# The first heads in another order, the context weights loaded early, and the experts' splits in pieces

## The chip, the cores and the metric

The kernel runs on the eight cores of one Trainium2 chip. Each core works on one half of the tokens of one of four sequences, and the cores exchange nothing. The metric is the device time of one execution in microseconds, which is that of the slowest core. "Same" means within 2% of the kernel before.

A core has TensorE (PE, with its weight loads as PEld), VectorE (DVE), ScalarE (ACT), GpSimd (POOL) and the queue of SyncE (SP), which here issues the transfers. They run their own instruction streams in order and meet at semaphores.

## What is computed

One decoder layer in three stages, each followed by adding its input and a layer norm over 512 features:

```
x = ln(x + attention(x))        # 16 heads, low-rank q (192) and kv (128), rope on 64 of 128
x = ln(x + cross(x, context))   # 16 heads of 32; 48 "main" and 16 "dca" keys, two softmaxes
x = ln(x + experts(x))          # 6 of 8 by gate, 512 -> 256 -> 512 each, and a shared one of 512

# keys and values of the context (64 rows of 256), the part that the change touches:
k_dca, v_dca = split(y[:, -16:] @ Wkv_dca + bkv_dca)
k, v         = y[:, :-16] @ Wk + bk, y[:, :-16] @ Wv + bv
```

Every large product is made in three passes: an operand is rounded to `x_hi`, the rest is `x_lo = x - x_hi`, and the product is `hi*hi + lo*hi + hi*lo` in float32r. So each weight needs a rounding (ACT, sometimes DVE) and a subtraction (POOL or DVE) before PE can use it.

## The kernel before, in words

**Attention** (`attention_phase`). A core has 256 query tokens (two tiles of 128, t = 0 and 1) and 512 keys. After the projections down to the latents come 16 periods, one for each head n. In period n, PE turns the probabilities of head n tile by tile (`turn`, L458), makes the scores of head n+1 behind each (`scores`, L441), weighs the latents (`weigh`, L472), and makes `values` and `output` of the heads before. Even periods hold `q_project` of a later pair of heads, odd ones `k_project`; these and the context's projections share one bank, QK, so each waits until the one before it has been read out. ACT has the exponentials (L725) and the roundings, DVE the row maxima, the normalisation (L965) and the `_lo` parts of what lies in PSUM (`split_k`, L948), POOL the rotations (`turn_q`, L230 to L237), the `_lo` of q (L242) and of the weights (L1153, L1158). The q of a pair goes out through a swap of halves that SP issues as four small transfers (L269).

The order is written out by hand. In the last lines of the tensor block (L571 to L600) `early_fill` issues 5 and 8 matmuls whose result nobody reads, before and behind the first scores. In period 0, `q_project(2)` stands at the end, behind `weigh(0)`; it waits for `k_lo_kept` of pair 1, which DVE writes at the end of its period 0.

The context's projection (`project_ctx`, L507) is made four times, in periods 2, 3, 4 and 5: main keys, dca keys, main values, dca values. ACT copies the first of each two with a mask, and DVE adds the second with the other mask (L995). The weights come in two transfers of 1,024 KB into the buffer `stage`: SP issues the first (L307) behind the swap of pair 1, the second (L316) once PE has done with the first (`kv_done` 2). The bias rows come in by a product of `sel` (which row) and `rows` (their hi and lo parts).

**Cross attention** (`cross_phase`). While it runs, the first two experts' weights are loaded and split; POOL makes three quarters of `gu_lo` (L1674) in one instruction of 128 x 1536 and DVE the last quarter (L1679).

**Experts** (`ffn_phase`). For each of 8 experts (6 routed, the shared one as 2 halves) PE makes `gate_up` (L1793, 48 matmuls) and `down` (L1808, 12). The raw weights, and their hi and lo parts, have two buffers each. SP loads in this order: gate/up of k, then down of k, each once the buffer's old contents are split: gate/up of k waits for `gu_lo` and `gu_lo_rest` of k-2, down of k for `dn_lo` of k-2 (L1768). ACT rounds (L1664, L1687), POOL and DVE subtract (L1674, L1679, L1692). DVE also has the routing (L1963 to L1997), and ACT one exponential for it (L1898), between two of the table loads of its Silu.

## Time and profile before

| | us |
|---|---|
| median of 3 runs (lowest to highest) | 287.12 (286.62 to 296.75) |
| the profiled execution's own time | 287.24 |
| its span on the slowest core, 7 | 285.4 |
| spans of the cores 0 to 7 | 283.7, 280.8, 282.8, 278.9, 283.5, 281.2, 282.8, 285.4 |
| PE busy (share of the span) | 257.3 (90%) |
| DVE, ACT, POOL busy | 204.3 (72%), 166.2 (58%), 144.7 (51%) |

The profile is of one execution, on the slowest core. Its time is 1.84 us above the span. Busy times overlap, and a busy PE may run at half its clock, so the stretches in which PE is idle or its granted clock is below 1.00 are the ones to look for. In the page's forty slices (7.1 us each) PE is at seven tenths or less in the first, the 6th (36 to 43 us), the 11th (71 to 78), the 22nd (150 to 157), the 26th (178 to 186), the 34th (235 to 243) and the last.

### The profile page before, as it was taken

What the parts mean: (1) busy time and instruction counts of PE and PEld (TensorE: products, weight loads), DVE (VectorE), ACT (ScalarE), POOL (GpSimd) and SP (SyncE); (2) the same over time, 40 slices, a digit from 0 to 9 for tenths busy, and PEclk for the clock granted to TensorE, in tenths of its full rate; (3) what the DMA queues carried; (4) which work ended last, traced back from release to release, by engine and by line L of the source; (5) the groups of instructions that cost most, each with busy time, mean ns of one, the idle gap of its engine ahead of it and who ended that gap; (6) DMA issues with size and microseconds to landing.
All of it is one profiled execution on the core that took longest, in us unless ns stands there. A gap on an engine that the chain in (4) does not pass through costs nothing. (4 is left out here: it accounts for less than half of the span.)

```text
span 285.4 us, 4465 instructions; the slowest of 8 cores (278.9 to 285.4 us)
## 1 busy us (share of the span) xinstructions
PE 257.3 (90%) x1528; PEld 214.7 (75%) x1528; DVE 204.3 (72%) x402; ACT 166.2 (58%) x339; POOL 144.7 (51%) x108
## 2 busy tenths in 40 slices
PE   7999949999799999999996889799889996999992
PEld 7988738677478878788775668586779986999892
DVE  2395696866458798989995484589645989895644
ACT  3388865766357768677869533455637474523342
POOL 3065694382184675957656527443322566653520
PEclk9999997999799999999999999869999997999997
DMA  5991472218017130303000506700024775643001
GB/s 120 310 304 70 100 189 59 98 38 243 26 32 229 55 101 8 106 7 107 0 1 2 147 9 173 272 9 0 2 54 120 199 184 187 227 136 103 0 0 73
DMA packets 15538, 29.27 MB, mean 103 GB/s; under 512 B 2726, under 2 KB 5350, under 8 KB 15516
## 3 DMA queue, kind: packets, MB, share of 16 engines
q1 hardware_dynamic: 15516, 28.99, 34.9%
q8 instruction: 12, 0.20, 0.3%
q14 instruction: 10, 0.08, 0.1%
HBM read 26.95 MB, written 0.52 MB: 96 GB/s over the span
## 5 line engine op out<-in xcount | busy, mean ns | idle before, releaser
L1158 POOL TENSOR_TENSOR wvo_lo<-wvo_raw,wvo_hi 128x1280 fp32r<-128x1280 f32 x8 | 23.5, 2936 | 18.0 <-ACT wvo_hi L714 18.0
L1793 PE MATMUL GU<-xT_hi,gu_hi 128*128 128x256 f32 x112 | 29.3, 292 | 2.7 <-issue 2.2
L725 ACT ACTIVATE X<-X,neg_max 128x512 f32<-128x512 f32 x32 | 21.1, 660 | 15.3 <-DVE neg_max L953 14.8
L1674 POOL TENSOR_TENSOR gu_lo<-gu_raw,gu_hi 128x1536 fp32r<-128x1536 f32 (+1 forms) x8 | 25.4, 3172 | 8.5 <-ACT gu_hi L1664 6.3
L1793 PE MATMUL GU<-xT_hi,gu_lo 128*128 128x256 f32 x112 | 29.0, 289 | 0.0
L970 DVE TENSOR_TENSOR pT_lo<-TR,pT_hi 128x512 fp32r<-128x512 f32 x32 | 21.8, 683 | 9.3 <-ACT pT_hi L732 9.1
L1793 PEld LDWEIGHTS GU<-xT_hi,gu_hi 128*128 128x128 f32 x112 | 22.2, 198 | 3.8 <-issue 2.6
L965 DVE TENSOR_SCALAR probs<-X,inv 128x512 f32<-128x512 f32 x32 | 24.0, 751 | 1.2
L2057 POOL TENSOR_TENSOR fh_lo<-h,fh_hi 128x256 fp32r<-128x256 f32 x12 | 9.3, 772 | 28.7 <-DVE fh_hi L1941 28.7
L953 DVE TENSOR_REDUCE neg_max<-X 128x1 f32<-128x512 f32 x32 | 21.8, 681 | 2.9 <-PE X L441 2.9
L458 PE MATMUL TR<-ident,probs 128*128 128x128 f32 x128 | 20.3, 283 | 2.4 <-DVE probs L965 1.3
L1793 PEld LDWEIGHTS GU<-xT_hi,gu_lo 128*128 128x128 f32 x112 | 22.2, 198 | 0.2
L472 PE MATMUL M<-pT_hi,c_hi 128*128 128x256 f32 x64 | 19.2, 300 | 2.4 <-DVE pT_lo L970 2.4
L242 POOL TENSOR_TENSOR q_lo<-q_rot,q_hi 128x512 fp32r<-128x512 f32 x7 | 9.0, 1280 | 23.2 <-ACT q_hi L691 23.2
L732 ACT ACTIVATE pT_hi<-TR 128x512 fp32r<-128x512 f32 x32 | 18.1, 593 | 4.4 <-PE TR L458 4.3
L458 PEld LDWEIGHTS TR<-ident,probs 128*128 128x128 f32 x128 | 15.6, 145 | 6.4 <-issue 2.5
L1692 DVE TENSOR_TENSOR dn_lo<-dn_raw,dn_hi 128x1024 fp32r<-128x1024 f32 x8 | 17.8, 2225 | 2.8 <-ACT dn_hi L1687 2.6
L1153 POOL TENSOR_TENSOR wqk_lo<-wqk_raw,wqk_hi 128x640 fp32r<-128x640 f32 x8 | 12.5, 1564 | 12.9 <-ACT wqk_hi L721 12.9
L1793 PE MATMUL GU<-xT_lo,gu_hi 128*128 128x256 f32 x112 | 18.4, 287 | 0.0
L472 PE MATMUL M<-pT_lo,c_hi 128*128 128x256 f32 x64 | 18.0, 282 | 0.0
L472 PE MATMUL M<-pT_hi,c_lo 128*128 128x256 f32 x64 | 18.0, 282 | 0.0
L1886 ACT ACTIVATE silu<-GU,bias 128x256 f32<-128x256 f32 x16 | 7.4, 473 | 17.1 <-PE GU L1793 17.1
(408 smaller groups left out, 819.2 us busy)
## 6 DMA issues: line engine op xcount, KB each, us to landing
gu_raw<-in_wgu_dram SPq DMA_DIRECT2D x6, 1024.0 KB, 7.9
wvo_raw<-in_wvo_dram SPq DMA_DIRECT2D x8, 640.0 KB, 5.1
dn_raw<-in_wdn_dram SPq DMA_DIRECT2D x6, 512.0 KB, 5.3
wqk_raw<-in_wqk_dram SPq DMA_DIRECT2D x8, 320.0 KB, 6.8
stage<-in_xwkv_dram SPq DMA_DIRECT2D x2, 1024.0 KB, 7.9
stage<-in_xwq_dram SPq DMA_DIRECT2D x1, 1024.0 KB, 6.9
stage<-in_xwo_dram SPq DMA_DIRECT2D x1, 1024.0 KB, 6.9
gu_raw<-in_wsu_dram SPq DMA_DIRECT2D x2, 512.0 KB, 5.5
```

The lines of the kernel that those rows point to most:

```text
L458: mm = pe.transpose(TR[t][:, k * P:(k + 1) * P], probs[:, t, k * P:(k + 1) * P], ident[:, :])
L472: mm = pe.matmul(latent, lhsT, rhs, start=k == 0 and i == 0, stop=k == TT - 1 and i == 2)
L725: act.activation(S[t][:, :], S[t][:, :], ACT.Exp, bias=neg_max[:, n % 2, t:t + 1], scale=1.0, accum_out=total[:, n % 2, t:t + 1]).then_inc ...
L732: act.activation(pT_hi[:, :, t * P:(t + 1) * P], TR[t][:, :].rearrange("p (k q) -> p k q", k=TT), ACT.Copy).then_inc(s["pT_hi_kept"], 1)
L953: dve.tensor_reduce(neg_max[:, n % 2, t:t + 1], S[t][:, :], AX.X, ALU.max, negate=True)\
L965: dve.tensor_scalar(probs[:, t, :], S[t][:, :], inv[:, n % 2, t:t + 1], None, ALU.mult)\
L970: dve.tensor_tensor(pT_lo[:, :, t * P:(t + 1) * P], TR[t][:, :].rearrange("p (k q) -> p k q", k=TT), f32(pT_hi[:, :, t * P:(t + 1) * P]), ...
L1153: pool.tensor_tensor(wqk_lo[:, j % 2, :], wqk_raw[:, j % 2, :], f32(wqk_hi[:, j % 2, :]), ALU.subtract)\
L1158: pool.tensor_tensor(wvo_lo[:, j % 2, :], wvo_raw[:, j % 2, :], f32(wvo_hi[:, j % 2, :]), ALU.subtract)\
L1674: pool.tensor_tensor(gu_lo[:, k % 2, 0:POOL_D, 0:width(k)], gu_raw[:, k % 2, 0:POOL_D, 0:width(k)], f32(gu_hi[:, k % 2, 0:POOL_D, 0:width( ...
L1692: dve.tensor_tensor(dn_lo[:, k % 2, :, :], dn_raw[:, k % 2, :, :], f32(dn_hi[:, k % 2, :, :]), ALU.subtract).then_inc(s["dn_lo"], 1)
L1793: mm = pe.matmul(GU[k % 2 * HT + a][:, u * NQ:(u + 1) * NQ], lhsT, rhs, start=i == 0, stop=i == len(steps) - 1)
```

## The change

Five pieces of text, in the same file:

1. **First heads.** PE makes the scores of head 0 ahead of `q_project(1)`; the 13 filling matmuls are gone. `q_project(2)` goes from the end of period 0 into period 1, and `k_project(2)` to the end of period 1. ACT, DVE and POOL follow (`first_period`): ACT rounds the keys of pair 1 between the two turned tiles, DVE splits them ahead of the normalisation.
2. **Context.** Its projection is made twice (periods 2 and 4), each time of one product for the bias and four for main and dca together, with a `ctxT` whose other columns are zero; the masks, and DVE's two joining instructions, are gone. `sel` is loaded by POOL's queue straight into place. DVE's and ACT's work on the bias rows goes forward, the `_lo` of the rows goes to POOL.
3. **Early loads.** The first 1,024 KB of context weights are issued once x is turned; the values' weights have places of their own (the buffers of `v_wide` and `x1`, in use only later), and are issued ahead of the swap of pair 1.
4. **Experts' start.** ACT rounds the down weights of experts 0 and 1 first, DVE splits them first; the last quarter of expert 2's gate/up is split behind the routing. A Silu on one column loads the table ahead.
5. **Pieces.** POOL's share of `gu_lo` is three instructions of 512 (or 256) columns in place of one of 1536 (or 768).

```diff
@@ -283,39 +284,38 @@
     sp.dma_start(wa_raw[:, DT // 2:, :], wa[:, DT // 2:, :]).then_inc(s["wa_more_loaded"], 16)
-    for u, tiles in enumerate((slice(0, 1), slice(1, 2), slice(2, TT))):
-        load_x(u, tiles)
+    load_x(0, slice(0, 1))
+    load_x(1, slice(1, 2))
+    sp.wait_ge(s["rows_set"], 1)
+    sp.dma_start(rows_raw[0:BIASES, :], dram["xrows"]).then_inc(s["x_loaded2"], 16)
+    load_x(2, slice(2, TT))
...
     sp.dma_start(norm_w[:, :], dram["norm_w"]).then_inc(s["small_loaded"], 16)
-    sp.wait_ge(s["rows_set"], 1)
-    sp.dma_start(rows_raw[0:BIASES, :], dram["xrows"]).then_inc(s["rows_loaded"], 16)
...
     sp.dma_start(tab[:, :, :, :], dram["rope_T"]).then_inc(s["tab_loaded"], 16)
-    for dst, name in ((sel_raw[:, :, :], "sel"), (masks[:, :], "xmasks"), (ctx_in[:, :], "ctx"),
-                      (ln_wb[:, :, :], "xln_wb"), (head_mask[:, :, :], "head_mask"),
-                      (vmask[:, :, :], "vmask")):
+    for dst, name in ((ctx_in[:, :], "ctx"), (ln_wb[:, :, :], "xln_wb"),
+                      (head_mask[:, :, :], "head_mask"), (vmask[:, :, :], "vmask")):
...
     load_vo(0)
-    load_vo(1)
+    wkv = dram["xwkv"].rearrange("(k p) j n -> p k j n", p=P)
+    sp.wait_ge(s["xT_done"], TT)
+    sp.dma_start(xwkv, wkv[:, :, 0:2, :]).then_inc(s["stage_loaded"], 16)
...
     load_qk(3)
-    wkv = dram["xwkv"].rearrange("(k p) j n -> p k j n", p=P)
+    for g in range(2):
+        sp.dma_start(v_in[g], wkv[:, :, 2 + g, :]).then_inc(s["v_loaded"], 16)
+    load_vo(1)
...
     copy_rotated_keys()
-    sp.wait_ge(s["xT_done"], TT)
-    sp.dma_start(xwkv, wkv[:, :, 0:2, :]).then_inc(s["stage_loaded"], 16)
...
         load_vo(j)
-        if j == 3:
-            sp.wait_ge(s["kv_done"], 2)
-            sp.dma_start(xwkv, wkv[:, :, 2:4, :]).then_inc(s["stage_loaded"], 16)
         if j == 4:
-            sp.wait_ge(s["kv_done"], 4)
+            sp.wait_ge(s["kv_done"], 1)
...
@@ -504,19 +499,20 @@
+        pe.wait_ge(s["ctx_kept"], 1)
+        pe.wait_ge(s["rows_kept"], 2)
+        pe.wait_ge(s["sel_loaded"], 16)
         if j == 0:
-            pe.wait_ge(s["ctx_kept"], 1)
-            pe.wait_ge(s["rows_kept"], 2)
-            pe.wait_ge(s["small_made"], 3)
-        pe.wait_ge(s["stage_loaded"], 16 * (j // 2 + 1))
-        if j % 2 == 0:
-            pe.wait_ge(s["k_lo_kept"], 2 * (j // 2 + 3))
+            pe.wait_ge(s["stage_loaded"], 16)
         else:
-            pe.wait_ge(s["q_kept"], j // 2 + 3)
+            pe.wait_ge(s["v_loaded"], 32)
+        pe.wait_ge(s["k_lo_kept"], 2 * (j + 3))
         pe.matmul(QK[:, :], sel[:, QT + j, :], rows[:, :], start=True, stop=False)
-        for k in range(CT):
-            mm = pe.matmul(QK[:, :], ctxT[:, k, :], xwkv[:, k, j % 2, :], start=False, stop=k == CT - 1)
+        for g in range(2):
+            weights = v_in[g] if j else xwkv[:, :, g, :]
+            for k in range(CT):
+                mm = pe.matmul(QK[:, :], ctxT[:, g, k, :], weights[:, k, :], start=False,
+                               stop=g == 1 and k == CT - 1)
...
@@ -550,21 +545,22 @@
                 k_project(1)
-        if n == 0:
-            weigh(0)
-        if 0 <= n - 1 - KV_PERIOD < 4:
-            project_ctx(n - 1 - KV_PERIOD)
+        if n == 1:
+            q_project(2)
+        if n in KV_PERIODS:
+            project_ctx(KV_PERIODS.index(n))
         if n >= 2:
...
         after_ctx(n)
-        if n % 2 == 0 and n // 2 + 2 < PAIRS:
+        if n and n % 2 == 0 and n // 2 + 2 < PAIRS:
             q_project(n // 2 + 2)
-        if n % 2 == 1 and n // 2 + 2 < PAIRS:
+        if n > 1 and n % 2 == 1 and n // 2 + 2 < PAIRS:
             k_project(n // 2 + 2)
-        if n:
-            weigh(n)
+        weigh(n)
+        if n == 1:
+            k_project(2)
@@ -582,18 +578,15 @@
     q_project_first(0)
-    q_project_first(1)
     pe.wait_ge(s["abT_lo_kept"], 3)
...
     turn_rotated_keys()
+    q_project_first(1)
     seed(1)
+    for t in range(QT):
+        scores(0, t)
     q_project(1)
     turn_ctx()
-    early_fill(S[0], START_FILL)
-    for t in range(QT):
-        scores(0, t)
-    pe.wait_ge(s["ctx_kept"], 1)
-    early_fill(M, FIRST_FILL)
     for n in range(H):
@@ -745,6 +738,20 @@
+    def first_period():
+        keep_turned(0, 0)
+        keep_k(1)
+        keep_turned(0, 1)
+        act.wait_ge(s["seeded"], QT)
+        split_vo(0, 0)
+        softmax(1, 0)
+        split_q(1)
+        split_vo(0, 1)
+        softmax(1, 1)
+        keep_latent(0)
+        split_qk(3)
@@ -753,29 +760,25 @@
             softmax(n + 1, 0)
-        if n in (KV_PERIOD + 1, KV_PERIOD + 3):
-            i = (n - 1 - KV_PERIOD) // 2
-            act.wait_ge(s["kv_done"], 2 * i + 1)
-            act.activation((k_sel, v_sel)[i][:, :], QK[:, :], ACT.Copy, scale=masks[:, 0:1])\
-               .then_inc(s["kv_masked"], 1)
-        if n:
-            keep_values(n - 1)
-        else:
-            split_qk(3)
+        if n == 1:
+            keep_q(2)
+        if n in KV_PERIODS:
+            i = KV_PERIODS.index(n)
+            act.wait_ge(s["kv_done"], i + 1)
+            act.activation((k_sel, v_sel)[i][:, :], QK[:, :], ACT.Copy).then_inc(s["kv_kept"], 1)
+        keep_values(n - 1)
...
             softmax(n + 1, 1)
-        if n == 0:
-            keep_k(1)
-            keep_latent(0)
...
             keep_q(j)
-        if n % 2 == 1 and j < PAIRS:
+        if n > 1 and n % 2 == 1 and j < PAIRS:
             keep_k(j)
-        if n:
-            keep_latent(n)
+        keep_latent(n)
+        if n == 1:
+            keep_k(2)
...
@@ -835,33 +840,29 @@
     act.activation(warm[:, 1:2], eps_a[:, 0:1], ACT.Exp)
-    act.wait_ge(s["scaled"], QT + TT)
-    act.activation(c_hi[:, :, :], qc[:, :, QR:QR + KVR], ACT.Copy).then_inc(s["c_split"], 1)
     keep_k_first(0)
...
     split_q_first(0)
+    act.wait_ge(s["scaled"], QT + TT)
+    act.activation(c_hi[:, :, :], qc[:, :, QR:QR + KVR], ACT.Copy).then_inc(s["c_split"], 1)
     keep_q_first()
...
     keep_k_first(1)
-    keep_q(1)
-    act.wait_ge(s["turned_ctx"], 1)
-    for c in range(2):
-        op = act.activation(ctxT[:, :, c * KEYS:(c + 1) * KEYS],
-                            M[:, 0:CT * KEYS].rearrange("p (k n) -> p k n", n=KEYS), ACT.Copy)
-    op.then_inc(s["ctx_kept"], 1)
     softmax(0, 0)
...
     softmax(0, 1)
+    keep_q(1)
+    act.wait_ge(s["turned_ctx"], 1)
+    act.wait_ge(s["rows_set"], 3)
+    for c in range(2):
+        for g, (o, e) in enumerate(((0, MAIN), (MAIN, KEYS))):
+            op = act.activation(ctxT[:, g, :, c * KEYS + o:c * KEYS + e],
+                                M[:, 0:CT * KEYS].rearrange("p (k n) -> p k n", n=KEYS)[:, :, o:e], ACT.Copy)
+    op.then_inc(s["ctx_kept"], 1)
     split_qk(2)
-    act.wait_ge(s["seeded"], QT)
-    for part in range(2):
-        split_vo(0, part)
-    act.wait_ge(s["centred"], 2)
-    act.activation(rows[:, :], rows_raw[:, :], ACT.Copy).then_inc(s["rows_kept"], 1)
-    act.wait_ge(s["context_loaded"], 96)
-    act.activation(sel[:, :, :], sel_raw[:, :, :], ACT.Copy).then_inc(s["rows_kept"], 1)
-    for n in range(H):
+    first_period()
+    for n in range(1, H):
         period(n)
@@ -986,14 +987,8 @@
             row_max(n + 1, 1)
-        if n in (KV_PERIOD + 2, KV_PERIOD + 4):
-            i = (n - 1 - KV_PERIOD) // 2
-            of = (k_sel, v_sel)[i]
-            dve.wait_ge(s["kv_masked"], i + 1)
-            dve.wait_ge(s["kv_done"], 2 * i + 2)
-            dve.scalar_tensor_tensor(out=of[:, :], in0=QK[:, :], scalar=masks[:, 1:2], in1=of[:, :],
-                                     op0=ALU.mult, op1=ALU.add).then_inc(s["kv_joined"], 1)
+        if n == 0:
+            split_k(1)
...
@@ -1161,9 +1151,16 @@
     pool.memset(q_first[:, 1, :], 0.0).then_inc(s["rows_set"], 1)
+    pool.memset(ctxT[:, :, :, :], 0.0).then_inc(s["rows_set"], 1)
+    pool.dma_start(sel[:, :, :], dram["sel"]).then_inc(s["sel_loaded"], 16)
...
     turn_k()
+    pool.wait_ge(s["k_rot"], 1)
+    pool.wait_ge(s["rows_kept"], 1)
+    pool.tensor_tensor(rows[LOW:LOW + BIASES, :], rows_raw[0:BIASES, :], f32(rows[0:BIASES, :]), ALU.subtract)\
+        .then_inc(s["rows_kept"], 1)
+    pool.wait_ge(s["rows_kept"], 2)
...
@@ -1671,8 +1668,10 @@
 pool.wait_ge(s["gu_hi"], k + 1)
-pool.tensor_tensor(gu_lo[:, k % 2, 0:POOL_D, 0:width(k)], gu_raw[:, k % 2, 0:POOL_D, 0:width(k)],
-                   f32(gu_hi[:, k % 2, 0:POOL_D, 0:width(k)]), ALU.subtract).then_inc(s["gu_lo"], 1)
+for d in range(POOL_D):
+    op = pool.tensor_tensor(gu_lo[:, k % 2, d, 0:width(k)], gu_raw[:, k % 2, d, 0:width(k)],
+                            f32(gu_hi[:, k % 2, d, 0:width(k)]), ALU.subtract)
+op.then_inc(s["gu_lo"], 1)
...
@@ -1886,17 +1886,18 @@
+    experts["split_dn_hi"](act, 0)
+    experts["split_dn_hi"](act, 1)
     act.wait_ge(experts["small_loaded"], 64)
+    act.activation(warm[:, :], bias[:, 0, 0, 0:1], ACT.Silu)
     hidden(0, 0)
...
     hidden(0, 1)
-    experts["split_dn_hi"](act, 0)
     experts["split_gu_hi"](act, 2)
...
     act.activation(w[:, :, :], gate[:, :, :], ACT.Exp).then_inc(s["routed"], 1)
-    experts["split_dn_hi"](act, 1)
     for k in range(1, N_EXP):
@@ -1952,11 +1953,11 @@
     dve.wait_ge(experts["small_loaded"], 64)
+    experts["split_gu_rest"](dve, 1)
+    experts["split_dn"](dve, 0)
     hidden(0, 0)
-    experts["split_gu_rest"](dve, 1)
+    experts["split_dn"](dve, 1)
     hidden(0, 1)
-    experts["split_dn"](dve, 0)
-    experts["split_gu_rest"](dve, 2)
...
@@ -2004,7 +2005,7 @@
                .then_inc(s["bd_split"], 1)
-        if k and k + 2 < N_EXP:
+        if k + 2 < N_EXP:
             experts["split_gu_rest"](dve, k + 2)
...
@@ -2132,10 +2133,11 @@
-    sel = np.zeros((2 * LOW, QT + BIASES - 1, P))
-    for i, j in enumerate([0] * QT + list(range(1, BIASES))):
-sel[[j, LOW + j], i] = 1
-    masks = {"sel": sel, "xmasks": np.stack([main, ~main], axis=1), "head_mask": head.transpose(1, 0, 2), "vmask": cols}
+    sel = np.zeros((2 * LOW, ROWS, P))
+    for i, (j, k) in enumerate([(0, 0)] * QT + [(1, 2), (3, 4), (5, 5)]):
+sel[[j, LOW + j], i] += main
+sel[[k, LOW + k], i] += ~main
+    masks = {"sel": sel, "head_mask": head.transpose(1, 0, 2), "vmask": cols}
```

On PE, the end of period 0 and the start of period 1 (`TR<-ident,probs` is `turn`, `X<-k_hi,q_hi` the scores, `M<-pT_hi,c_hi` is `weigh`, `QK<-qaT_hi,wqk_hi` is `q_project`). Before:

```order
L472 MATMUL M<-pT_hi,c_lo 128x256
L409 MATMUL QK<-qaT_hi,wqk_hi 128x256
L409 MATMUL QK<-qaT_lo,wqk_hi 128x256
L409 MATMUL QK<-qaT_hi,wqk_lo 128x256
...
L458 MATMUL TR<-ident,probs 128x128 x4
L441 MATMUL X<-k_hi,q_hi 128x512
L441 MATMUL X<-k_lo,q_hi 128x512
```

and in the changed kernel:

```order
L467 MATMUL M<-pT_hi,c_lo 128x256
L453 MATMUL TR<-ident,probs 128x128 x4
L436 MATMUL X<-k_hi,q_hi 128x512
L436 MATMUL X<-k_lo,q_hi 128x512
...
L404 MATMUL QK<-qaT_hi,wqk_hi 128x256
L404 MATMUL QK<-qaT_lo,wqk_hi 128x256
L404 MATMUL QK<-qaT_hi,wqk_lo 128x256
...
L478 MATMUL TR<-ol_hi,wvo_hi 128x256
```

The ten matmuls of `q_project(2)` stood between the weighing and the next turn, and now stand behind the scores of head 2.

The queue of SP from the last of the small loads, before:

```order
L298 DMA vmask<-in_vmask_dram 128x256
L258 DMA wvo_raw<-in_wvo_dram 128x1280 x2
L253 DMA wqk_raw<-in_wqk_dram 128x640 x2
L269 DMA q_swap<-q_raw 32x256 x4
L281 DMA k_hi<-k_hi 64x512 x2
L281 DMA k_lo<-k_lo 64x512 x2
L307 DMA stage<-in_xwkv_dram 128x2x1024
...
L258 DMA wvo_raw<-in_wvo_dram 128x1280
...
L316 DMA stage<-in_xwkv_dram 128x2x1024
```

and in the changed kernel:

```order
L299 DMA vmask<-in_vmask_dram 128x256
L259 DMA wvo_raw<-in_wvo_dram 128x1280
L303 DMA stage<-in_xwkv_dram 128x2x1024
L254 DMA wqk_raw<-in_wqk_dram 128x640 x2
L307 DMA v_wide<-in_xwkv_dram 128x2x512
L307 DMA x<-in_xwkv_dram 128x2x512
L259 DMA wvo_raw<-in_wvo_dram 128x1280
L270 DMA q_swap<-q_raw 32x256 x4
L282 DMA k_hi<-k_hi 64x512 x2
```

All of the context's weights now stand ahead of the first `q_swap`; the second load of `stage`, far behind it before, has become those of `v_wide` and `x`.

ACT at the start of the experts (`w` is the routing's exponential), before:

```order
L1886 ACT_TABLE_LOAD
L1886 ACTIVATE silu<-GU,bias 128x256
L1892 ACTIVATE gateT<-X,bg 8x256
L1886 ACTIVATE silu<-GU,bias 128x256
L1687 ACTIVATE dn_hi<-dn_raw 128x1024
L1664 ACTIVATE gu_hi<-gu_raw 128x2048
L1898 ACT_TABLE_LOAD
L1898 ACTIVATE w<-gate 128x16
L1687 ACTIVATE dn_hi<-dn_raw 128x1024
L1886 ACT_TABLE_LOAD
```

and in the changed kernel:

```order
L1686 ACTIVATE dn_hi<-dn_raw 128x1024 x2
L1892 ACT_TABLE_LOAD
L1892 ACTIVATE fwarm<-bias 128x1
L1886 ACTIVATE silu<-GU,bias 128x256
L1895 ACTIVATE gateT<-X,bg 8x256
L1886 ACTIVATE silu<-GU,bias 128x256
L1661 ACTIVATE gu_hi<-gu_raw 128x2048
L1900 ACT_TABLE_LOAD
L1900 ACTIVATE w<-gate 128x16
L1886 ACT_TABLE_LOAD
L1886 ACTIVATE silu<-GU,bias 128x256 x2
```

Both down splits have moved ahead of the first Silu.

## Rows read from the trace of the kernel before

**Rows 1.** Stages of core 7: start:end, length, engines' busy us, PEclk, DMA share, GB/s

```profile
43.94:50.35 6.41, 6.30 (x33) 5.44 (x33) 3.90 (x9) 4.01 (x10) 3.13 (x3) 0.78 0.36 88
50.35:60.12 9.77, 9.77 (x51) 7.21 (x52) 7.37 (x15) 7.44 (x15) 4.11 (x3) 1.00 0.14 56
...
68.58:81.96 13.38, 11.45 (x52) 7.88 (x51) 6.52 (x13) 7.18 (x15) 3.37 (x2) 0.87 0.22 70
...
98.09:105.27 7.18, 6.58 (x40) 5.25 (x39) 6.37 (x13) 3.96 (x10) 7.10 (x5) 1.00 0.38 110
50.35:90.42 40.07, 38.13 (x186) 27.64 (x187) 26.93 (x51) 23.25 (x49) 20.16 (x13) 0.96 0.34 98
210.73:285.40 74.67, 67.01 (x463) 62.21 (x463) 52.43 (x86) 32.89 (x43) 30.55 (x23) 0.96 0.41 123
```

**Rows 2.** Timeline of PE, first heads: start, us, instruction, idle before

```profile
28.85 0.39 PE L441 MATMUL X<-k_hi,q_hi 128*128 128x512 f32 x1
...
37.91 0.38 PE L472 MATMUL M<-pT_hi,c_hi 128*128 128x256 f32 x1 [1.79 <-DVE pT_lo L970]
...
41.81 0.36 PE L409 MATMUL QK<-qaT_hi,wqk_hi 128*128 128x256 f32 x1 [2.21 <-DVE k_lo L948]
```

**Rows 3.** Timeline of ACT, POOL and DVE, first heads

```profile
44.05 0.60 ACT L663 ACTIVATE q_raw<-QK 128x512 f32<-128x512 f32 x1 [3.09 <-PE QK L409]
...
36.17 1.54 POOL L1153 TENSOR_TENSOR wqk_lo<-wqk_raw,wqk_hi 128x640 fp32r<-128x640 f32 x1
37.66 1.29 POOL L242 TENSOR_TENSOR q_lo<-q_rot,q_hi 128x512 fp32r<-128x512 f32 x1
...
48.42 1.29 POOL L232 TENSOR_TENSOR q_swap<-q_swap,tab 128x512 f32<-128x512 f32 x1 [2.42 <-DMA q_swap<-q_raw]
...
38.59 0.75 DVE L965 TENSOR_SCALAR probs<-X,inv 128x512 f32<-128x512 f32 x1
```

**Rows 4.** Timeline of PE: two of the context's four projections

```profile
62.89 1.98 PE L519 MATMUL QK<-stage,ctxT 128*128 128x512 f32 x4
64.31 0.80 PE L493 MATMUL Y<-wvo_hi,o_hi 128*128 128x512 f32 x1
...
72.93 0.49 PE L517 MATMUL QK<-rows,sel 64*128 64x512 f32 x1 [1.93 <-DMA stage<-in_xwkv_dram]
73.35 3.08 PE L519 MATMUL QK<-stage,ctxT 128*128 128x512 f32 x4
```

**Rows 5.** Chain of waits, experts: start, us, what

```profile
219.57 1.78 DVE dn_lo L1692
...
221.83 8.65 DMA gu_raw<-in_wgu_dram
...
237.78 7.48 PE GU L1793 x48
...
248.05 5.74 PE GU L1793 x48
```

**Rows 6.** Timeline of DVE, then POOL: cross attention and experts

```profile
181.19 1.56 DVE L1570 TENSOR_TENSOR xdev<-xdevT,xdev 16x256 fp32r<-16x256 f32 x1 [1.47 <-ACT xdev L1483]
...
233.40 3.67 DVE L1692 TENSOR_TENSOR dn_lo<-dn_raw,dn_hi 128x1024 fp32r<-128x1024 f32 x1 [1.00 <-ACT dn_hi L1687]
237.00 0.68 DVE L1679 TENSOR_TENSOR gu_lo<-gu_raw,gu_hi 128x512 fp32r<-128x512 f32 x1
...
179.02 3.45 POOL L1674 TENSOR_TENSOR gu_lo<-gu_raw,gu_hi 128x1536 fp32r<-128x1536 f32 x1 [2.16 <-DVE gu_hi L1670]
```

**Rows 7.** Stage of core 7 while the weights load

```profile
20.00:24.00 4.00, 3.56 (x22) 2.72 (x22) 3.30 (x9) 3.30 (x6) 2.71 (x3) 1.00 0.66 255
```

**Rows 8.** Core 3, the fastest: two stages, and PE ahead of expert 3

```profile
49.72:86.42 36.70, 36.47 (x186) 26.93 (x187) 26.91 (x51) 23.24 (x49) 21.35 (x14) 1.00 0.39 124
206.33:278.90 72.57, 65.53 (x463) 60.72 (x463) 54.32 (x86) 32.89 (x43) 30.52 (x23) 0.99 0.37 126
...
232.78 0.36 PE L1793 MATMUL GU<-xT_hi,gu_hi 128*128 128x256 f32 x1 [1.62 <-issue]
```

61 lines of the change are left out of this document (28 added, 33 removed).

## The prediction

> **What bounds the kernel now.** I read the cores first, then the stages, then the waits of PE in each stage that runs long. The profiled execution took 287.24 us, and the median of the three runs is 287.12, so a sum made against the one stands for the other. The span ends at 285.4 us [rows 1]; what lies around it, 1.84, I leave as it is. PE is busy for 90% of the span, so time can only come from stretches in which it idles or runs at its lower clock. Four stretches stand out.
>
> - First heads. PE has three gaps between 28.85 and 43.94 us; the last two are 1.79 us (DVE's part of the probabilities) and 2.21 us, for `k_lo` of the second pair, which keeps `q_project(2)` and with it period 1 back [rows 2]. After them the clock falls: 0.78 in the next 6.41 us [rows 1].
> - Period 4 of the attention (68.58 to 81.96) takes 13.38 us, its like, period 2, 9.77 [rows 1]. PE waits 1.93 us for the second half of the context weights, and the products behind the wait take 3.08 us in place of 1.98, at the lower clock [rows 4].
> - Cross attention: a DVE instruction of 16 x 256 takes 1.56 us while POOL works on one of 3.45 us from 179.02 on [rows 6].
> - Experts: the stage takes 74.67 us on core 7 [rows 1] and 72.57 on core 3 [rows 8]. The chain goes back from PE's start at 237.78 to the 8.65 us transfer of expert 3's gate/up weights, issued at 221.83, and from there to `dn_lo` of expert 0, finished at 221.35 (219.57 + 1.78): the load was queued behind that of the down weights, which waited for it [rows 5]. What PE itself waits for last is DVE's quarter of `gu_lo`, 237.00 to 237.68, late since `dn_lo` before it took 3.67 us [rows 6]. The first 48 matmuls then take 7.48 us, later ones 5.74 [rows 5].
>
> **The change, part by part.** Times are those of core 7.
>
> *First heads, 3.6 us less.* Ahead of the first scores now stand one projection of ten matmuls and five fills less. What ends last before them is DVE's `q_lo` of head 0, at about 26.3 by DVE's instructions in a row, so they start 2.5 us ahead of 28.85 [rows 2]. Less of this is left further on: the bank of the first turned tile is free only when ACT has read `q_project(1)` out of it, now behind both exponentials, at about 31.1, so the first turn gains 1.4. `weigh(0)` comes at 35.8 instead of 37.91 [rows 2]. The next turn needs only head 1's probabilities. They were ready at 39.34 [rows 3] and PE got there at 43.94; I put them at 38.5. The scores of head 2 then wait for `q_lo` of pair 1. From ACT's copy of q to POOL's `q_swap` there are 48.42 - 44.65 = 3.8 us, in which SP issues four transfers and they land; behind it come two instructions of 1.29, one of 1.54 and the `q_lo` of 1.29 [rows 3]: 31.1 + 3.8 + 1.3 + 1.3 + 1.5 + 1.3 = 40.3. From there PE's own work is two scores, a turn, `q_project(2)`, values, weighing and `k_project(2)`, 6.4 us: period 2 starts at 46.7 in place of 50.35. The 13 filling matmuls are worth nothing by themselves: they filled waits. `q_project(2)` costs the same where it stands now. The rows' `_lo` on POOL (about 1.3) stands where POOL waited for `c_hi`, and ACT's and DVE's bias work lies in gaps before 18 us; if that cover goes, up to 1 us. SP's new wait ahead of two loads is over at 14.3 us, and what is queued behind it is not used before 32.
>
> *Context, 3.4 us less in periods 2 to 5.* These took 40.07 us. The wait and the low clock go: 13.38 - 9.77 = 3.6 [rows 1]. Each of the two projections now has 1.42 us more (62.89 to 64.31 [rows 4]), so periods 2 and 4 take 9.77 + 1.42 = 11.19. Periods 3 and 5 lose theirs, but cannot fall below an odd period without one, 7.18 [rows 1], where DVE's chain holds PE. Together 36.7. DVE's two joining instructions lie beside PE. On core 3, which had almost no wait, the four periods took 36.70 [rows 8]: there this term is about nothing.
>
> The early weights are 2.1 MB that the queue now moves before the first swap. At 255 GB/s, the rate of 20 to 24 us [rows 7], with that stretch and the next ones given to them, they end at about 30 us, just ahead of the swap at 31.
>
> *Cross attention, 1.0 us less.* The DVE instruction ran from 181.19 to 182.75, and POOL's from 179.02 to 182.47 [rows 6]. In pieces POOL lets go at about 181.4, and DVE is done at 181.8. The Trainium skill says in "SBUF — State Buffer", section "Who interferes with whom", that a DVE instruction with both inputs in SBUF and a GpSimd instruction that reads SBUF exclude each other, the later one for as long as the earlier runs; by that rule, the trace agrees. Were these spans chance, this term would be 0 and the sum 1 us higher.
>
> *Experts, 3.8 us less.* ACT's `dn_hi` of expert 0 and DVE's `dn_lo` now come in the first 3 us of the stage. `dn_lo` is done at about 213.4 in place of 221.35, and the load of expert 3 goes out at 214. Behind 1.2 MB already under way and 0.5 ahead of it, it lands at 222 to 226 instead of 230.5. Its splits are then over by 232, and PE comes for them at 235.4: no wait, no low clock. The stage takes 70.9, which is core 3's 72.57 less its wait of 1.62 [rows 8]. Expert 2's last quarter now stands behind the routing, at 225.5 to 227.2, against 226.9 when PE wants it: at most 0.4 us, taken as nothing. Three pieces cost POOL some 0.3 us more per expert, in slack of 4 us.
>
> *Sum:* 285.4 - 3.6 - 3.4 - 1.0 - 3.8 = 273.6, and with 1.84 around the span 275.4. The other cores come to nearly the same, since those that lose less to the weights lose more in the first heads. The slowest of eight counts, though, and the first heads still have idle stretches (about 1.5, 1.3 and 1.2 us between 34 and 40.3). One spell at the lower clock there costs what it cost before, 1.6 us (6.41 us at 0.78, against 4.8 without it). I add it: **277 us**.
>
> The Trainium skill ("TensorE: Matmul & The Clock Gate", section "Why this matters for your kernels") advises against idle gaps between bursts of matmuls, and so speaks against taking out the fills. By it the first heads would not gain 3.6 us but lose some of it again. The rows show a fall of the clock behind 2 us gaps with the fills in place.
>
> **The rivals.**
>
> *The swap queues behind the early loads (0.14).* If the queue moves at 200 rather than 255 to 300 GB/s, as with all cores loading it might, it ends near 35 us, and the scores of head 2 come 4 us later; the term of the first heads is gone: 281. For it speaks that the swap's chain has no slack at 40.3; against it, the measured 255 GB/s [rows 7].
>
> *The experts' wait stays (0.08).* If expert 3's load lands where it did, or POOL's pieces and DVE's instructions take turns until 236, the 3.8 us stay: 281.
>
> *Low clock through the first heads (0.08).* Without the fills PE is busy about half of 30 to 40 us. If the clock is at 1.2 GHz from 31 to 47, the 11 us of matmuls there take 22, of which the gaps take up 4: 7 us more, 284, no change by measure.
>
> *Slower (0.04).* The same mechanism, but lasting: nothing refills the pipe and PE is at half clock on into periods 2 and 3, where it has no gaps, so every microsecond of such time costs half of itself. It decides from about 20 us of low clock beyond the forecast (+10, 287); at 34 us of it, 294. Against it: the lowest of the stages of core 7 is 0.78, over 6.41 us [rows 1].
>
> *It does what it says, and the sum is right* has the rest, 0.66.
>
> **How the numbers follow.** A measurement here tells 2% from no change, 5.7 us: faster ends at 281.4. The forecast's own case spans 273.5 to 280 by its bounds (no clock spell and the DVE hand-overs a little shorter; or two spells and 1 us of lost cover). The two cases at 281 stretch the range to 283. Faster 0.80 (0.66 and two thirds of the 0.22 at 281), same 0.16, slower 0.04.
>
> **What would show it.** In the new profile: period 2's first turn near 46.7 us and no PE wait for `k_lo` before 42; periods 2 to 5 alternating 11.2 and 7.2 us, without a wait for the context weights; the load of expert 3 issued within 4 us of the stage's start and no wait of PE before its `gate_up`; `xdev` under 0.9 us; the experts' stage under 71.5 us. I am wrong if the swap of pair 1 lands after 36 us, if the clock is below 0.8 over more than 8 us in the first heads, or if POOL's three pieces together with what they wait for take over 7 us.

## The result, and the profile after

| | before | after |
|---|---|---|
| median, us (lowest to highest, runs) | 288.33 (286.62 to 296.75, 4) | 277.61 (277.17 to 294.39, 4) |
| the profiled execution, us | 287.24 | 277.98 |
| its span, slowest core | 285.4, core 7 | 276.2, core 0 |

The ratio is 0.968, with a 95% interval from 0.964 to 0.973. Some executions of any of these kernels run slower, with a lower granted clock on all cores of a die; the highest times are of this kind, and the ratios leave them out. The forecast was 277 us, in a range from 273 to 283. Its total holds, but it is made of one term that was much too large and several that were somewhat too small.

The stages first. These are the windows of core 0, the slowest after the change (start and end, length, busy time of the five engines, granted clock of PE, DMA share, GB/s):

```profile
28.04:50.58 22.54, 18.29 (x89) 14.64 (x90) 15.22 (x28) 14.59 (x35) 14.95 (x12) 0.85 0.26 76
50.58:62.04 11.46, 11.46 (x55) 7.93 (x54) 7.59 (x15) 7.80 (x15) 5.92 (x4) 1.00 0.29 94
62.04:68.18 6.14, 6.14 (x41) 5.44 (x39) 5.02 (x10) 4.32 (x10) 6.06 (x5) 1.00 0.47 136
68.18:79.62 11.44, 11.44 (x56) 7.92 (x55) 6.51 (x13) 7.07 (x15) 3.46 (x3) 1.00 0.07 26
79.62:86.25 6.63, 6.45 (x41) 5.27 (x39) 5.82 (x12) 3.96 (x10) 6.55 (x5) 1.00 0.50 131
50.58:86.25 35.67, 35.49 (x186) 26.55 (x184) 24.94 (x49) 23.16 (x49) 22.00 (x14) 1.00 0.29 86
86.25:205.50 119.25, 108.23 (x620) 85.92 (x621) 93.82 (x201) 78.05 (x175) 68.56 (x49) 0.99 0.23 68
205.50:276.20 70.70, 65.27 (x463) 60.78 (x463) 51.01 (x86) 33.50 (x44) 36.34 (x35) 0.99 0.40 130
```

The first row is the rest of the first heads, from the first scores to period 2; its clock is 0.85. Periods 2 to 5 follow one by one and then together: PE is idle for 0.18 us of 35.67, where core 7 took 40.07 before [rows 1] and core 3 36.70 [rows 8]. The last row is the experts' stage, 70.70 in place of 74.67 [rows 1].

| us | predicted | core 0 of after |
|---|---|---|
| period 2 starts at | 46.7 | 50.58 |
| periods 2 to 5 | 36.7 | 35.67 |
| period 6 to the experts | 119.3 | 119.25 |
| experts' stage | 70.9 | 70.70 |
| around the span | 1.84 | 1.78 |
| one spell at the lower clock | 1.6 | in the first row |
| sum | 277 | 278.0 |

So the first heads are the question. PE's timeline there (start, length, engine, line, what it does, and in brackets the idle time ahead with what ended it), core 0 of after:

```profile
28.04 0.50 PE L436 MATMUL X<-k_hi,q_hi 128*128 128x512 f32 x1 [1.68 <-DVE q_lo L914]
33.71 0.63 PE L453 MATMUL TR<-ident,probs 128*128 128x128 f32 x4 [0.66 <-ACT q_raw L656]
38.36 0.39 PE L467 MATMUL M<-pT_hi,c_hi 128*128 128x256 f32 x1 [1.51 <-DVE pT_lo L971]
41.25 0.66 PE L453 MATMUL TR<-ident,probs 128*128 128x128 f32 x4 [1.20 <-DVE probs L966]
42.80 0.80 PE L436 MATMUL X<-k_hi,q_hi 128*128 128x512 f32 x1 [0.89 <-POOL q_lo L243]
```

The waits of 1.51, 1.20 and 0.89 us are the idle stretches that the prediction named. The first one, 1.68 us ahead of the first scores, it did not have. What PE waited for, with what POOL and ACT did beside it:

```profile
24.35 0.72 DVE L910 TENSOR_TENSOR q_rot<-q_cos,q_swap 128x256 f32<-128x256 f32 x1
26.54 1.44 DVE L914 TENSOR_TENSOR q_lo<-q_rot,q_hi 128x256 fp32r<-128x256 f32 x1
23.51 1.28 POOL L1161 TENSOR_TENSOR rows<-rows_raw,rows 6x512 fp32r<-6x512 f32 x1
26.45 1.26 POOL L1166 TENSOR_TENSOR c_lo<-qc,c_hi 128x512 fp32r<-128x512 f32 x1 [1.66 <-ACT c_hi L847]
25.70 0.62 ACT L847 ACTIVATE c_hi<-qc 128x512 fp32r<-128x512 f32 x1
```

`q_lo` took 1.44 us, and was over 0.27 us behind POOL's `c_lo`, which had started just ahead of it. `q_rot` took 0.72, and was over 0.28 us behind POOL's `rows`, the instruction that the change has moved to POOL. The same two instructions before, on core 7:

```profile
23.96 0.43 DVE L909 TENSOR_TENSOR q_rot<-q_cos,q_swap 128x256 f32<-128x256 f32 x1
26.43 0.43 DVE L913 TENSOR_TENSOR q_lo<-q_rot,q_hi 128x256 fp32r<-128x256 f32 x1
```

Both took 0.43, with POOL idle beside `q_lo`, from 25.80 to 27.28, and beside `q_rot`, up to 24.53. The change rounds `c_hi` three ACT instructions later, and so pushes `c_lo` under `q_lo`. Then the clock, in four us from 28 (core 0, and core 4, one of the two on which it stayed up):

```profile
28.00:32.00 4.00, 3.96 (x12) 3.05 (x13) 2.25 (x5) 2.65 (x7) 2.74 (x4) 0.60 0.41 166
28.00:32.00 4.00, 3.53 (x18) 2.75 (x18) 2.89 (x6) 2.92 (x9) 2.74 (x4) 1.00 0.42 165
```

PE looks busier on core 0 (3.96 of 4.00), with 12 matmuls where core 4 has 18. The clock was at 1.00 there on all eight cores before. Now it falls, to 1.2 from 2.4 GHz, on six of eight.

Further on the profile shows what was forecast. Cross attention, PE's wait for `xdev` and DVE's instruction on core 0; the experts' stage, which starts at 205.50, SP's issues, DVE's and POOL's splits, and from the page's chain the products of experts 2 and 3:

```profile
178.41 0.59 DVE L1567 TENSOR_TENSOR xdev<-xdevT,xdev 16x256 fp32r<-16x256 f32 x1 [1.46 <-ACT xdev L1480]
179.06 0.39 PE L1349 MATMUL X<-xbk,xdev 96*128 96x256 f32 x1 [0.87 <-DVE xdev L1567]
```

```profile
206.78 1.22 DVE L1691 TENSOR_TENSOR dn_lo<-dn_raw,dn_hi 128x1024 fp32r<-128x1024 f32 x1
208.49 0.42 SPq L1765 DMA_DIRECT2D gu_raw<-in_wgu_dram  x1
223.47 5.23 POOL L1672 TENSOR_TENSOR gu_lo<-gu_raw,gu_hi 128x512 fp32r<-128x512 f32 x3
```

```profile
221.79 5.74 PE GU L1793 x48
230.33 5.74 PE GU L1793 x48
```

`dn_lo` of expert 0 is done 2.5 us into the stage, expert 3's load goes out 3.0 us in, its splits are over at 228.7, and PE comes at 230.33: 48 matmuls in 5.74 us where they took 7.48 [rows 5].

### The profile page after: what moved, and what is told of

The parts are those of the page before. It is cut to its first block and busy times, and to the rows that moved or that the text cites. A ratio compares the mean times of both kernels' runs of the same rounds, so it can differ in the third digit from the quotient of the medians.

```text
span 276.2 us, 4448 instructions; the slowest of 8 cores (272.2 to 276.2 us)
## 1 busy us (share of the span) xinstructions
PE 250.0 (91%) x1513; PEld 208.9 (76%) x1513; DVE 200.7 (73%) x399; ACT 166.3 (60%) x341; POOL 154.0 (56%) x127
## 5 line engine op out<-in xcount | busy, mean ns | idle before, releaser
L1672 POOL TENSOR_TENSOR gu_lo<-gu_raw,gu_hi 128x512 fp32r<-128x512 f32 (+1 forms) x24 | 31.4, 1335 | 7.5 <-ACT gu_hi L1661 5.4
L1793 PE MATMUL GU<-xT_hi,gu_hi 128*128 128x256 f32 x112 | 28.2, 284 | 0.5 <-PEq L1218 0.5
L1793 PE MATMUL GU<-xT_hi,gu_lo 128*128 128x256 f32 x112 | 28.0, 282 | 0.0
L1793 PEld LDWEIGHTS GU<-xT_hi,gu_hi 128*128 128x128 f32 x112 | 21.4, 191 | 1.2 <-ACT xT_hi L1511 0.9
L1793 PEld LDWEIGHTS GU<-xT_hi,gu_lo 128*128 128x128 f32 x112 | 21.4, 191 | 0.3
L1886 ACT ACTIVATE silu<-GU,bias 128x256 f32<-128x256 f32 x16 | 7.6, 474 | 21.6 <-PE GU L1793 21.5
L436 PE MATMUL X<-k_hi,q_hi 128*128 128x512 f32 x32 | 16.0, 501 | 2.6 <-DVE q_lo L914 1.7
```

The source lines that it names most:

```text
L436: mm = pe.matmul(S[t][:, :], lhsT, rhs, start=i == 0, stop=i == 2)
L1672: op = pool.tensor_tensor(gu_lo[:, k % 2, d, 0:width(k)], gu_raw[:, k % 2, d, 0:width(k)], f32(gu_hi[:, k % 2, d, 0:width(k)]), ALU.subtract)
L1793: mm = pe.matmul(GU[k % 2 * HT + a][:, u * NQ:(u + 1) * NQ], lhsT, rhs, start=i == 0, stop=i == len(steps) - 1)
```

## Experiments

The single parts first, each put alone into the kernel before, all on one chip. Their edits are hunks of the change.

**Pieces alone** (part 5).

```diff
-        pool.tensor_tensor(gu_lo[:, k % 2, 0:POOL_D, 0:width(k)], ...)
+        for d in range(POOL_D):
+            op = pool.tensor_tensor(gu_lo[:, k % 2, d, 0:width(k)], ...)
```

> The kernel before with POOL's three instructions in place of one as its only edit. If DVE's 16 x 256 instruction in the cross attention was long because POOL's long instruction was running, it falls from 1.53 to about 0.6 us on every core, PE's wait behind it from 1.85 to 0.9, and the stretch between the attention's period 6 and the experts' first product loses 1 us, up to 2 where the clock then no longer falls; the load of expert 3 is still issued 11 us into the experts' stage and PE still waits there: 1 to 2 us faster than before, ratio 0.993 to 0.997. The rival, that the pieces also free DVE for the down weights in the experts' stage and so end the wait there by themselves, gives 4 to 5 us, ratio 0.984.

Measured: 286.59 us, ratio 0.9948 (0.9907 to 0.9989). `xdev` takes 0.58 or 0.59 us on all eight cores, period 6 to the experts 117.8 to 119.0 us (119.9 to 120.3 before). In the experts' stage PE still waits for expert 3, 0.25 to 2.3 us, now for POOL's last piece. So the cross attention's term is the pieces', and the experts' wait is not ended by them.

**Experts' order alone** (part 4).

```diff
+            experts["split_dn_hi"](act, 0)
+            experts["split_dn_hi"](act, 1)
...
+            experts["split_gu_rest"](dve, 1)
+            experts["split_dn"](dve, 0)
             hidden(0, 0)
-            experts["split_gu_rest"](dve, 1)
+            experts["split_dn"](dve, 1)
             hidden(0, 1)
-            experts["split_dn"](dve, 0)
-            experts["split_gu_rest"](dve, 2)
```

> The kernel before with the experts' new order of splits alone. Theory: the order alone brings the load of expert 3 forward, from 11 us into the stage to 4, and PE's wait before its products goes; the stage loses 2 us on every core and 3.8 on those whose clock fell behind the wait, ratio 0.987 to 0.993. Rival: without the pieces DVE's splits are held up by POOL's long instructions, a wait of 1 us or more stays, and the gain is under 1.5 us, ratio above 0.995.

Measured: 287.76 us, ratio 0.9953 (0.9903 to 1.0003). By time alone this is the rival's number, above 0.995, with an interval that reaches into the theory's range; the trace tells the two apart. On core 4, and on core 2 in the middle of the stage:

```profile
211.33:276.61 65.28, 65.28 (x463) 60.80 (x463) 51.45 (x80) 31.71 (x41) 30.31 (x22) 1.00 0.40 133
225.00:245.00 20.00, 20.00 (x128) 18.90 (x127) 17.64 (x30) 10.06 (x13) 10.89 (x8) 0.81 0.42 148
```

On core 4 PE is busy for all of the 65.28 us from the first product to the last, without one wait, just as after the whole change; before it was 67.1 on the best cores. The load of expert 3 goes out 2.75 us behind that of expert 2, in place of 10.9. On cores 0 to 3 the same stage took 68.4 to 69.9 us, though PE has no wait there either: the clock was 0.81 for 20 us and more. This fall came without a gap. It is not the order's: on the same chip the pieces alone have 0.81 in this stage on all eight cores, and take 68.3 to 70.4 us. It hid the gain in the time. The order alone removes the wait; the rival, that it needs the pieces, falls.

**Both**, without the attention's edits:

> The kernel before with the experts' order and the pieces, without the edits of the attention. If the two are separate their gains add up: 1 to 2 us from the cross attention and 2 to 3.8 from the experts, together 4.8, ratio 0.983. If the pieces are what makes the order work, it is more than the sum of the two single ones by 1 us or more. With the attention's edits alone it should add up to the 0.968 of the whole change; a gap of over 1 us would mean that the parts overlap.

Measured: 286.34 us, 2.0 below the kernel before by the medians, and not the 4.8 expected; there is no ratio. PE has no wait for expert 3, and the same fall of the clock is in the profile (66.9 us of products on cores 4 to 7, 69.2 on cores 0 to 3). The trace shows both parts, the time not their sum.

**Attention's edits alone** (parts 1 to 3).

> The kernel with the first heads', the context's and the loads' edits, without those of the experts. By the two traces the attention's period 6 starts 4.2 us earlier on the slowest core (86.25 in place of 90.42), so 4 us faster, ratio 0.986, if the parts add up. By the prediction's own terms it would be 7.0 us, ratio 0.976. In the stretch up to 32 us the clock is at its lower level on six cores of eight, as with all parts together; if it isn't, the fall there is chance.

Measured: 283.94 us, ratio 0.9873 (0.9783 to 0.9963): about the 4 us that the trace gave, not the 7.0 of the prediction's terms. The three single ratios multiply to 0.978, the whole change is at 0.968. By medians this run and the one with both experts' parts give 4.4 and 2.0 us, and the whole change 9 to 11. The expectation had called a gap of over 1 us a sign that the parts overlap; the intervals of half a per cent and more and the 0.81 spells on that chip can hide as much, and the gap is not resolved. `xdev` is at 1.53 us again on all cores, and PE's clock falls between 28 and 32 us on three cores, not on the six of the change.

Now the first heads, in four kernels made from the change, on another chip.

**`c_hi` early.**

```diff
+            act.wait_ge(s["scaled"], QT + TT)
+            act.activation(c_hi[:, :, :], qc[:, :, QR:QR + KVR], ACT.Copy).then_inc(s["c_split"], 1)
             keep_k_first(0)
             keep_rotated_keys(0)
             split_q_first(0)
-            act.wait_ge(s["scaled"], QT + TT)
-            act.activation(c_hi[:, :, :], qc[:, :, QR:QR + KVR], ACT.Copy).then_inc(s["c_split"], 1)
```

> The whole change, with ACT's rounding of c (c_hi) back ahead of the first keys, as in the kernel before. Theory: DVE's q_lo of head 0 took 1.45 us in place of 0.43 only since POOL's c_lo, which waits for c_hi, ran beside it; with c_hi early, c_lo is over before, q_lo takes 0.43, the first scores start 1.0 us earlier relative to the seeding matmuls, PE's wait ahead of them falls from 1.68 to 0.7 us, and the clock stays at 1.00 from 28 to 32 us on all cores. Period 2 then starts 2 to 3 us earlier than with the change as it is (46.7 to 47.7 on the slowest core), and the time is 275 us, ratio 0.955 to 0.962. Rival: the clock falls since the fills are gone; then q_lo is short, but the clock still is about 0.57 there, and the gain is 1 us or less, ratio 0.965.

DVE, POOL and PE of core 0, and the clock of cores 0 and 4 (28 to 32, then core 4 from 40):

```profile
26.18 0.43 DVE L914 TENSOR_TENSOR q_lo<-q_rot,q_hi 128x256 fp32r<-128x256 f32 x1
24.88 1.27 POOL L1166 TENSOR_TENSOR c_lo<-qc,c_hi 128x512 fp32r<-128x512 f32 x1 [0.45 <-DVE q_rot L910]
26.66 0.51 PE L436 MATMUL X<-k_hi,q_hi 128*128 128x512 f32 x1 [0.68 <-DVE q_lo L914]
```

```profile
28.00:32.00 4.00, 3.34 (x21) 2.69 (x20) 3.87 (x8) 3.58 (x12) 2.83 (x4) 1.00 0.40 156
28.00:32.00 4.00, 3.34 (x21) 2.67 (x20) 3.87 (x8) 3.51 (x13) 2.84 (x4) 1.00 0.60 204
40.00:44.00 4.00, 2.67 (x8) 2.24 (x9) 2.69 (x5) 2.11 (x6) 4.00 (x3) 0.59 0.29 82
```

As the theory has it: `c_lo` is over at 26.15, `q_lo` takes 0.43, the wait is 0.68, and the clock is 1.00 from 28 to 32 us on all eight cores. What `c_lo` runs beside now, DVE's two `k_lo`, is as short as before: 0.68 and 0.69 us on core 7. The time is 276.10 us, ratio 0.9617 (0.9548 to 0.9685), at the edge of what was expected, and the slowest core starts period 2 at 50.47 us, not at 46.7 to 47.7, since the clock now falls later, between 40 and 44 us, on four cores.

**Five fills back, ahead of the first scores.**

```diff
             seed(1)
+            for _ in range(5):
+                pe.matmul(S[0][:, :], ident_r[:, :], cT_hi[:, :], start=True, stop=True)
             for t in range(QT):
                 scores(0, t)
```

> The whole change, with the five filling matmuls back ahead of the first scores. The rival of the two: the wait of 1.68 us ahead of the first scores is what the clock fell behind, and filled it no longer falls. Then the first scores start at the same time, the clock is 1.00 from 28 to 32 us on all cores, period 2 starts at 47.7 us on the cores that now have 49.7, ratio 0.962. If the clock falls because of the low activity over the whole stretch from 24 to 32 us, or later behind the other waits, five matmuls change nothing: ratio 0.968 as with the change.

DVE's `q_lo` is as long as in the change (1.46), and the fills stand in the wait; core 4:

```profile
26.68 1.38 PE L587 MATMUL X<-cT_hi,ident_r 128*128 128x512 f32 x5
28.55 0.50 PE L436 MATMUL X<-k_hi,q_hi 128*128 128x512 f32 x1 [0.49 <-DVE q_lo L916]
```

```profile
28.00:32.00 4.00, 3.51 (x19) 2.74 (x18) 2.90 (x6) 2.89 (x7) 2.97 (x5) 1.00 0.79 221
40.00:44.00 4.00, 2.81 (x12) 2.17 (x13) 2.96 (x6) 2.49 (x6) 4.00 (x3) 0.76 0.28 82
```

The clock is 1.00 from 28 to 32 on all cores here too, and here too it falls from 40 on four of them. 277.04 us, ratio 0.9644 (0.9597 to 0.9690): between the two expectations, and not told from the change by time. On the same chip the kernel of `late_values` below, with no fills and the same long `q_lo`, has the fall at 28 to 32 us on three of eight cores, so the eight cores of this run alone are thin evidence.

**Both.**

> The whole change with both: c_hi early and the five fills ahead of the first scores. If q_lo is the cause, this equals c_hi_back, less up to 0.4 us for fills that don't fit in a wait of 0.7 us (they take 1.1). If only the fills hold the clock, this is as fills_back, and 1.0 us ahead of it for the earlier scores. Ratio 0.955 to 0.962 by both theories; slower than 0.965 would speak against both.

275.91 us, ratio 0.9610 (0.9559 to 0.9660), like `c_hi` alone. The clock is 1.00 up to 40 us on all cores, and falls behind it on four.

**The values' weights loaded where they were** (buffers of their own, but late).

```diff
-            for g in range(2):
-                sp.dma_start(v_in[g], wkv[:, :, 2 + g, :]).then_inc(s["v_loaded"], 16)
             load_vo(1)
...
                 load_vo(j)
+                if j == 3:
+                    for g in range(2):
+                        sp.dma_start(v_in[g], wkv[:, :, 2 + g, :]).then_inc(s["v_loaded"], 16)
```

> The whole change, with the two loads of the values' context weights back in their old place in SP's queue (behind the weights of pair 3, about 63 us), but still into buffers of their own. If the early issue is what took PE's wait in period 4 away, the wait is back, 1 to 2.5 us, and behind it a lower clock on some cores: period 4 takes 12.5 to 14 us in place of 11.45, and the kernel is 1.5 to 3 us slower than the change, ratio 0.974 to 0.979. If the buffers of their own are enough, period 4 stays at 11.45 and the ratio is 0.968. If the early loads cost something in the first heads (the swap of pair 1 behind them), the swap's chain, 3.8 us in the change, gets shorter and period 2 starts earlier.

Core 1, PE, and SP's issue of the first half; period 4 as a window; and for comparison PE's product with the same weights in the change (`after`, core 1):

```profile
72.43 0.76 PE L511 MATMUL QK<-rows,sel 64*128 64x512 f32 x1 [3.22 <-DMA x<-in_xwkv_dram]
73.12 3.78 PE L515 MATMUL QK<-v_wide,ctxT 128*128 128x512 f32 x4
62.85 0.43 SPq L317 DMA_DIRECT2D v_wide<-in_xwkv_dram  x1
```

```profile
66.78:84.61 17.83, 14.61 (x57) 9.13 (x55) 6.52 (x13) 7.10 (x15) 3.48 (x3) 0.81 0.25 84
```

```profile
70.23 1.98 PE L514 MATMUL QK<-v_wide,ctxT 128*128 128x512 f32 x4
```

282.49 us, ratio 0.9846 (0.9784 to 0.9908), 5 us slower than the change, more than the 1.5 to 3 expected. A wait of 3.22 us is followed by a lower clock (four matmuls in 3.78 us in place of 1.98), so period 4 costs 17.83 us in place of 11.45. The eight cores have waits of 1.8 to 3.4 us there, the clock falls behind it on all of them, and period 4 takes 15.0 to 18.0 us. It is the early issue that took the wait away, and here a gap costs twice: once itself, once in the clock behind it. On no core does period 2 start earlier relative to the first scores than the 19.7 us of the change: the early loads cost the first heads nothing.

Last, four kernels on a third chip.

**Three waits filled**, with `c_hi` early: `hold` is the matmul of the fills above, five into `M` ahead of `weigh(0)`, four into `TR[1]` ahead of the turn of period 1, four into `S[0]` behind it.

```diff
+                    if n == 1 and t == 0:
+                        hold(TR[1], 4)
                     turn(n, t)
+                    if n == 1 and t == 0:
+                        hold(S[0], 4)
...
+                if n == 0:
+                    pe.wait_ge(s["ctx_kept"], 1)
+                    hold(M, 5)
                 weigh(n)
```

> The whole change with c_hi early, and with thirteen filling matmuls in the three waits that PE still has between 34 and 43 us: five ahead of weigh(0) (a wait of 1.5 us), four ahead of the turn of period 1 (1.2 us) and four behind it, ahead of the scores of head 2 (0.85 us). In c_hi_back the clock fell to 0.57 to 0.66 between 40 and 44 us on four cores of eight and their period 2 began at 47.9 to 50.5 us, that of the others at 46.4 to 47.1. If the fall comes of these waits, it is gone on all eight, period 2 starts at 46.4 to 47.2 everywhere, and the kernel is 1 to 3 us faster than with c_hi alone (ratio to it 0.990 to 0.996). If the fall comes of something else, the fills change nothing or cost up to 0.5 us, since the three waits end at DVE and POOL and not at PE.

> The change with c_hi early once more, to stand beside the others on one chip. Against the change itself 1 to 1.5 us faster (276.1 against 277.6 in earlier runs), if the earlier gain was no chance.

> The whole change as it is, for the comparison of the others on one chip: ratio to before 0.968 as in its first timing, within half a per cent.

| on one chip | median, us | ratio to before (95%) |
|---|---|---|
| the change again | 278.03 | 0.9687 (0.9649 to 0.9725) |
| `c_hi` early, again | 276.86 | 0.9639 (0.9594 to 0.9684) |
| three waits filled | 276.39 | 0.9630 (0.9591 to 0.9669) |

The change comes out as in its first timing, as expected. `c_hi` early is 1.2 us below it, within the 1 to 1.5 expected, though the two intervals overlap.

With the waits filled the clock is 1.00 from 28 to 52 us on all eight cores. Core 3 of it from 40:

```profile
40.00:44.00 4.00, 4.00 (x22) 2.96 (x21) 3.62 (x7) 2.83 (x7) 4.00 (x3) 1.00 0.25 82
```

Where period 2 starts, by core, each row one profiled execution (the fills and `c_hi` early on the second chip, the last row on the third); "a" marks a granted clock below 0.90 from 28 to 32 us, "b" one from 40 to 48:

| core | 0 | 1 | 2 | 3 | 4 | 5 | 6 | 7 |
|---|---|---|---|---|---|---|---|---|
| before | 53.50 b | 51.09 b | 50.80 b | 49.72 | 49.92 | 50.65 b | 52.08 b | 50.35 b |
| the change | 50.58 ab | 49.84 a | 49.67 a | 49.97 a | 47.73 | 50.10 a | 46.85 | 49.68 a |
| `c_hi` early | 46.39 | 46.97 | 48.39 b | 48.12 b | 50.47 b | 46.52 | 47.88 b | 47.07 |
| five fills | 47.66 | 49.66 b | 47.41 | 50.17 b | 49.81 b | 47.53 | 47.77 | 49.74 b |
| waits filled | 46.64 | 46.87 | 46.76 | 47.29 | 46.37 | 47.32 | 47.30 | 47.29 |

Every core now starts period 2 within 1 us of the others. On the same chip the slowest core starts it at 50.00 us with the change and at 49.40 with `c_hi` early. In time the fills bring 0.5 us over `c_hi` alone, which these runs do not tell from nothing, and not the 1 to 3 expected: that chip had few cores with a fall to begin with (two of eight), and the slowest cores are slow by something later (a clock of 0.94 from 145 to 175 us on cores 3, 6 and 7). For the same reason the step from two cores to none does not show by itself that the fills did it; over both chips it is 14 of 32 cores without these fills and 0 of 8 with them.

**The change without the pieces.**

> The whole change, with POOL's share of gu_lo in one instruction again. DVE's 16 x 256 instruction in the cross attention is back at 1.53 us on every core, PE's wait behind it at 1.85, and with the lower clock that follows the stretch from period 6 to the experts takes 120.0 us in place of 118.1 to 119.3; the experts' stage stays at 65.28 from its first product to its last, since there the order does the work. So 1 to 2 us slower than the change, ratio to before 0.972 to 0.975. Rival: the pieces also carry the experts' stage, which then has a PE wait again and is over 66 us.

279.70 us, ratio 0.9743 (0.9702 to 0.9785), 1.7 above the change. DVE beside POOL on core 0, and PE's wait:

```profile
172.40 3.45 POOL L1671 TENSOR_TENSOR gu_lo<-gu_raw,gu_hi 128x1536 fp32r<-128x1536 f32 x1 [2.23 <-DVE gu_hi L1667]
174.47 1.66 DVE L1567 TENSOR_TENSOR xdev<-xdevT,xdev 16x256 fp32r<-16x256 f32 x1 [1.46 <-ACT xdev L1480]
176.18 0.39 PE L1349 MATMUL X<-xbk,xdev 96*128 96x256 f32 x1 [1.94 <-DVE xdev L1567]
```

`xdev` starts while POOL is at it and is over 0.28 us behind POOL. Period 6 to the experts takes 119.4 to 121.1 us, with pieces 118.1 to 119.4. The products of the experts take the same with and without the pieces (65.3 to 66.9 us), and PE has no wait in them.

This stretch has the clearest reading of the clock. In the four profiles without pieces (before, this one, the order alone, attention alone) PE waits 1.8 to 2.4 us for `xdev`, and within 3 us behind it the clock falls to the lower level on 32 of 32 cores. In the ten profiles with pieces the wait is 0.87 to 1.3 us, and it falls on 8 of 80.

## Why the prediction was right or wrong

**First heads, 3.6 us less: wrong.** Core 7's period 2 starts 0.7 us earlier (49.68), the median of the cores about 1. The step that failed is the first one, "what ends last before them is DVE's `q_lo` of head 0, at about 26.3 by DVE's instructions in a row": the row was right, its durations were not. On core 7 of the change:

```profile
24.45 0.71 DVE L910 TENSOR_TENSOR q_rot<-q_cos,q_swap 128x256 f32<-128x256 f32 x1
26.64 1.45 DVE L914 TENSOR_TENSOR q_lo<-q_rot,q_hi 128x256 fp32r<-128x256 f32 x1
28.14 0.50 PE L436 MATMUL X<-k_hi,q_hi 128*128 128x512 f32 x1 [1.68 <-DVE q_lo L914]
```

For `q_lo` I took 0.43 us from the trace before, where POOL was idle, without asking what the later `c_hi` puts under it. It took 1.45. This is the exclusion that I had used for `xdev` one stage further on (the Trainium skill, "SBUF — State Buffer", section "Who interferes with whom"), and [rows 6] shows. `q_rot` has the same fault in small: it took 0.71 in place of 0.43 beside the `_lo` of the rows on POOL, which I had called free, and 0.70 to 0.73 on every core of the ten profiles with the attention's edits. So the first scores start at 28.14 in place of the forecast's 26.3 to 26.4: roughly 1.0 us is of `q_lo`, 0.3 of `q_rot`, and 0.6 is that core 7 was later from the start in this execution (ACT's first `rms` at 14.73, before at 14.09, the earliest of the eight cores). That part is not of the change, as the median of the eight cores hardly moved: 14.8 before, 14.9 after.

The other half came behind the first scores. Period 2 starts 21.55 us behind them on core 7, where the forecast has about 20.3 and cores with a steady clock have 19.7. So one fall of the clock is in it, and the chain itself is 0.6 us shorter than forecast. The two small errors cancel: `c_hi` early brings `q_lo` back to 0.43, and on the four cores whose clock stays up period 2 starts at 46.4 to 47.1 us, around the 46.7 of the forecast. On core 6 of the change, with a clock of 1.00 but the long `q_lo`, the scores of head 2 start at 40.47 (forecast 40.3) and period 2 6.4 us later, at 46.85; that core had its input early (`rms` at 13.64).

**"The 13 filling matmuls are worth nothing by themselves": not borne out.** Over five profiles of kernels with the long `q_lo` and no fills (the change twice, without pieces, late values, attention alone) the clock fell between 28 and 32 us on 19 of 40 cores, over the five with `c_hi` early, the fills or both on none of 40. One fall costs 1.3 to 1.9 us: with one, period 2 starts 21.0 to 21.6 us behind the first scores, without 19.7. That is the size of the 1.6 that I added for one spell; it was likelier, and earlier, than I had it. But the fills are only one way: with `c_hi` early the wait is short, the clock stays up without them, and five fills on top bring nothing that the time shows (275.91 against 276.10). Only the first five of the 13 were put back, on eight cores; the other eight were not tried in their old place, and in the kernel before, where they stood, the clock fell between 40 and 48 us on six cores. The Trainium skill ("TensorE: Matmul & The Clock Gate", section "Why this matters for your kernels") advises against idle gaps between bursts of matmuls. The trace agrees that gaps cost clock, and differs in the size: the section names longer gaps than these, and here the clock fell behind 1.68 us on 19 of 40 cores, behind 0.68 on none.

**Context, 3.4 us less: mechanism right, size too small.** 40.07 became 35.67, 4.4 less. Periods 2 and 4 are at 11.46 (forecast 11.19), but 3 and 5 at 6.14 and 6.63: the floor of 7.18 was taken from a later period of the attention and does not hold for these two. In that later period, 7.18 us long in the change too, PE waits for DVE; in periods 3 and 5, behind the long periods 2 and 4, it has no such wait:

```profile
98.46 0.36 PE L478 MATMUL TR<-ol_hi,wvo_hi 128*128 128x256 f32 x1 [0.37 <-DVE pT_lo L971]
```

The wait is 0.4 of the 1.0 us between them; the rest is open. Some of the gain is given back at once: period 6 takes 8.04 us on core 7 in place of 7.67, with waits for DVE that it did not have. So core 3, for which I had "about nothing", gained 1.0 too. That the early loads end ahead of the swap holds: from the end of ACT's copy to POOL's `q_swap` it is 3.8 us on core 7, as before.

**Cross attention, 1.0 us less: right.** `xdev` is at 0.58 to 0.60 us on all eight cores, PE's wait at 0.87 on core 0 in place of 1.85 on core 7; without the pieces both are back. In the whole stretch, from period 6 to the experts, core 7 gained 2.0 us (120.31 to 118.30), twice the term: the clock, which fell behind the wait on all eight cores before, falls there on one.

**Experts, 3.8 us less: right.** 70.70 against 70.9, and the order alone takes PE's wait away, as forecast. Expert 2's last quarter starts 14.8 us into the stage, as forecast. POOL's three pieces take 3.9 us (3.45 in one), and 5.2 where DVE works beside them, more than the 0.3 I gave them; the splits of expert 3 were over 1.6 us ahead of PE, not 3.4.

**The rivals.** The swap behind the early loads, and the experts' wait that stays, did not come. The low clock in the first heads did, in small: core 7 had 0.68 from 28 to 32 us and 0.52 from 32 to 40. By my own mark, below 0.8 over more than 8 us, it was there on that core, but not on the other seven. It cost core 7 no more than a short fall cost the others (21.55 us from the first scores to period 2 against 21.2 to 21.5), since PE had waits to spend there. The total is near 277 because on core 0 context and clock allowance together gave back 2.6 of the 3.9 us that the first heads missed; that is luck, not a confirmed sum.

## What to carry to other kernels

When an instruction moves on one engine, look at what it releases on another and what that will then run beside: `c_hi` went back by three ACT instructions and tripled a DVE instruction on the critical path. Matmuls that fill a wait may be worth something, even if nobody reads them, and a shorter wait is worth more: read the granted clock behind each wait, on every core, before calling them worth nothing. And check each single part by its stage in the trace, where it shows in tenths of a us, as the time of the slowest of eight cores shows it only through whatever the clock does.

## What was not expected of the hardware

- PE's clock was at 0.81 for 20 us with PE busy in all of it (core 2 of the experts' order alone, above); core 3 beside it had the same 0.81, and so had cores 0 and 1, while cores 4 and 5 stayed at 1.00 from the first product to the last, and cores 6 and 7 were at 0.96. On the third chip most cores were at 0.96 to 0.98 over these products, and on the second the products took 65.28 us on every core, as at full clock. The Trainium skill ("TensorE: Matmul & The Clock Gate", section "Why this matters for your kernels") has a clock of 13/16 for matmuls on all cores; the 0.81 agrees.
- A fall of the clock that was prevented at 28 us came between 40 and 48 instead on 14 of 32 cores, behind waits of 1.5, 1.2 and 0.8 us that had been there all along; in the five kernels that kept the long `q_lo` and had no fills it came there on 3 of 40. The kernel before, which has no fall at 28 either, has it at 40 to 48 on 6 of 8. Why it is more frequent when there is none at 28 stays open. With the three waits filled there was none on eight cores of one execution.
- How often a wait was followed by a fall differs much with its length: 0.68 us ahead of the first scores, on none of 24 cores; 0.87 to 1.3 for `xdev`, on 8 of 80; 1.68 ahead of the first scores, on 19 of 40; 1.8 to 2.4 for `xdev`, on 32 of 32; 1.8 to 3.4 in period 4 of the late values, on 8 of 8. Length is not all: the wait of 1.6 us in the experts' stage before had none behind it on 5 cores.
